# A transformer block with linear attention: the key bias moves from TensorE to VectorE, and key/value tiles move in TensorE's order

### What is the reference?

```python
feature = lambda u: elu(u) + 1.0                      # = exp(min(u, 0)) + relu(u)
q = feature(x @ Wq.T + bq)
k = feature(x @ Wk.T + bk)
v = x @ Wv.T + bv
KV = einsum('bhsd,bhsm->bhmd', k, v)
Z = 1.0 / (einsum('bhsd,bhd->bhs', q, k.sum(axis=2)) + 1e-06)
attn = einsum('bhsd,bhmd,bhs->bshm', q, KV, Z)
x = layernorm(x + attn @ Wo.T + bo)
h = layer_norm(x, ln1_g, ln1_b)
h = gelu(h @ ternary(w1).T + b1)                      # 256 -> 1024
h = layer_norm(h, ln2_g, ln2_b)
out = layernorm(x + h @ ternary(w2).T + b2)           # 1024 -> 256
```

### What was edited?

Before, ScalarE made exp(-relu(1 - M)) from the PSUM tile M, which held the key with bias and one added, and VectorE took the maximum of both. After, VectorE adds the bias to the rows in PSUM and writes the key to SBUF, which frees the bank; ScalarE makes exp(min(k, 0)) and relu(k) from it, with one relu more than before; GpSimd adds the two. The bias matmul is gone. TensorE does tiles 0, 1 and 2 of the keys and values among the attention tiles, and tile 3 behind the turnings of gelu; the last tile of `feed_2` comes after the turning of attn. VectorE adds tile 3's bias ahead of z. GpSimd sums tile 3 between its two powers. The cut diff:

```diff
 # TensorE, project_kv: no bias matmul; sum_state waits for k_made
-                        pe.matmul(M[bank][:], xt[:, ec, t * P:t * P + P], w[:, ec], start=(k == 0), stop=False)
+                        mm = pe.matmul(M[bank][:], xt[:, ec, t * P:t * P + P], w[:, ec], start=(k == 0),
+                                       stop=(k == 3 * EC - 1))
                         k += 1
-                pe.matmul(M[bank][:, 0:E], ones_r[:], bk_parts[:], start=False, stop=True).then_inc(m_filled, 1)
+                mm.then_inc(m_filled, 1)
 # TensorE, half(h)
                 attend(h, 1, tu)
-                if h.n >= 2:
-                    feed_2(h.ahead(-2), NT - 1, mu)
+                if near:
+                    project_kv(1, mu)
                 attend(h, 2, tu)
                 attend(h, 3, tu)
                 attn_drained = tu.first + tu.k
                 if near:
-                    project_kv(1, mu)
+                    project_kv(2, mu)
...
                     turn(tu, [(t, attn[:, t, c * P:c * P + P]) for t in range(NT)])
                 a_turned = tu.first + tu.k
+                if h.n >= 2:
+                    feed_2(h.ahead(-2), NT - 1, mu)
...
                 if near:
-                    for t in range(2, NT):
-                        project_kv(t, mu)
-                    kv_drained = mu.first + mu.k
-                    sum_state(h.ahead(2), first_keys_drained, range(0, 2))
+                    project_kv(3, mu)
+                    sum_state(h.ahead(2), range(0, 2))
 # ScalarE
+            def exp_keys(h, t, u):
+                act.wait_ge(m_drained, u + 1)
+                after(act, k_made, h.at(NT, t - 1))
+                act.activation(exp_k[:, t % 2], k_sb[:, t], ACT.Relu, scale=-1.0).then_inc(relu_k_made, 1)
                 act.wait_ge(relu_k_made, h.at(NT, t + 1))
+                act.activation(k_sb[:, t], k_sb[:, t], ACT.Relu)
                 act.activation(exp_k[:, t % 2], exp_k[:, t % 2], ACT.Exp, scale=-1.0).then_inc(exp_k_made, 1)
 # VectorE
-            def make_k(h, t, mu):
+            def key_rows(h, t, mu):
                 _, bank = mu.take()
-                dve.wait_ge(exp_k_made, h.at(NT, t + 1))
-                dve.tensor_tensor(k_sb[:, t], exp_k[:, t % 2], M[bank][:, 0:E], ALU.max).then_inc(m_drained, 1)
+                dve.wait_ge(v_taken, h.at(NT, t + 1))
+                dve.tensor_tensor(k_sb[:, t], M[bank][:, 0:E], bk_all[:], ALU.add).then_inc(m_drained, 1)
 # VectorE, half(h)
                     first_half_step(1)
+                if near:
+                    key_rows(h.ahead(2), 3, mu)
                 make_z(h)
                 for t in (2, 3):
...
-                    if near:
-                        make_k(h.ahead(2), t, mu)
 # GpSimd
+            def make_k(h, t):
+                pool.wait_ge(exp_k_made, h.at(NT, t + 1))
+                pool.tensor_tensor(k_sb[:, t], exp_k[:, t % 2], k_sb[:, t], ALU.add).then_inc(k_made, 1)
...
                 pool.tensor_tensor(r1[:, 1], var1[:, 1], minus_half[:], ALU.pow).then_inc(r1_made, 1)
+                if h.n < NH - 2:
+                    make_k(h.ahead(2), 3)
                 pool.tensor_tensor(r1[:, 0], var1[:, 0], minus_half[:], ALU.pow).then_inc(r1_made, 1)
...
             def half(h):
+                if h.n < NH - 2:
+                    for t in range(3):
+                        make_k(h.ahead(2), t)
                 power1(h)
```

More of the change, by code:

```diff
@@ L134, in block_kernel @@
         ones = sb("ones", [P, P])
-        ones_r = sb("ones_r", [P, P], F32R)
         head_mask = sb("head_mask", [P, HB, HD])
@@ L160, in block_kernel @@
         b1_lo = sb("b1_lo", [P, HC])
-        bk_parts = sb("bk_parts", [P, E], F32R)
-        bk_last = sb("bk_last", [2, E])
-        row_sign = sb("row_sign", [2, 1])
+        bk_all = sb("bk_all", [P, E])
         bv_all = sb("bv_all", [P, E])
@@ L236, in block_kernel @@
         wo_raw = y2[:, 0, 0:EC, :]
-        bk_row = y2[0:2, 1, NT - 1, :]
         w1_raw = g[:, 0:4, :].rearrange("p a s -> p (a s)")
@@ L263, in block_kernel @@
         exp_k_made = sem("exp_k_made")
+        v_taken = sem("v_taken")
+        k_made = sem("k_made")
         state_summed = sem("state_summed")
@@ L355, in _ @@
             pool.memset(ones[:], 1.0).then_inc(setup_made, 1)
-            pool.memset(f32(ones_r[:]), 1.0).then_inc(setup_made, 1)
-            pool.memset(f32(bk_parts[:]), 0.0).then_inc(setup_made, 1)
             pool.memset(minus_half[:], -0.5).then_inc(setup_made, 1)
@@ L361, in _ @@
             pool.memset(head_mask[:], 1.0).then_inc(setup_made, 1)
-            pool.wait_ge(setup_made, 7)
+            pool.wait_ge(setup_made, 5)
             pool.affine_select(out=ident[:], in_=ident[:], compare_op=ALU.not_equal, fill=1.0, base=0,
@@ L367, in _ @@
                                pattern=[[-HD, HB], [0, HD]], channel_multiplier=1).then_inc(setup_made, 1)
-            pool.wait_ge(setup_made, 9)
+            pool.wait_ge(setup_made, 7)
             pool.affine_select(out=head_mask[:], in_=head_mask[:], compare_op=ALU.is_ge, fill=0.0, base=HD - 1,
@@ L379, in rows_plus_bo @@
                 rows.then_inc(x_bo_made, 1)
+            def make_k(h, t):
+                pool.wait_ge(exp_k_made, h.at(NT, t + 1))
+                pool.tensor_tensor(k_sb[:, t], exp_k[:, t % 2], k_sb[:, t], ALU.add).then_inc(k_made, 1)
+            for t in range(NT):
+                make_k(Half(0), t)
+            for t in range(NT):
+                make_k(Half(1), t)
             pool.wait_ge(rows_loaded, 48)
@@ L529, in project_kv, with sum_state @@
                     for xt, w in ((xt_hi, wkv_hi), (xt_lo, wkv_hi), (xt_hi, wkv_lo)):
-                        pe.matmul(M[bank][:], xt[:, ec, t * P:t * P + P], w[:, ec], start=(k == 0), stop=False)
+                        mm = pe.matmul(M[bank][:], xt[:, ec, t * P:t * P + P], w[:, ec], start=(k == 0),
+                                       stop=(k == 3 * EC - 1))
                         k += 1
-                pe.matmul(M[bank][:, 0:E], ones_r[:], bk_parts[:], start=False, stop=True).then_inc(m_filled, 1)
-            def sum_state(h, kv_drained, tiles=range(NT)):
+                mm.then_inc(m_filled, 1)
+            def sum_state(h, tiles=range(NT)):
                 if h.par == 0 and h.n >= 2 and 0 in tiles:
                     pe.wait_ge(kv_made, (h.n // 2) * 2 * EC + 2 * EC * h.lap)
-                pe.wait_ge(m_drained, kv_drained)
+                pe.wait_ge(k_made, h.at(NT, tiles[-1] + 1))
                 for t in tiles:
@@ L619, in _ @@
                 project_q(Half(0), c, fu)
-            pe.wait_ge(prep, PREP_BK)
             pe.wait_ge(w_lo_made, 2)
@@ L629, in _ @@
             project_q(Half(1), 1, fu, at_hi, at_lo)
-            sum_state(Half(0), NT)
+            sum_state(Half(0))
             for t in range(NT):
@@ L640, in _ @@
             mm.then_inc(t_filled, 1)
-            sum_state(Half(1), 2 * NT)
+            sum_state(Half(1))
             assert tu.k == T_PRO and mu.k == M_PRO and fu.k == F_PRO
@@ L677, in half @@
                 if near:
-                    project_kv(1, mu)
-                    first_keys_drained = mu.first + mu.k
+                    project_kv(2, mu)
                 pe.wait_ge(t_drained, attn_drained)
@@ L708, in half @@
                 if near:
-                    sum_state(h.ahead(2), kv_drained, range(2, NT))
+                    sum_state(h.ahead(2), range(2, NT))
                 pe.wait_ge(t_drained, h_turned)
@@ L814, in exps_q, with take_values @@
                 act.activation(exp_q[:, c], exp_q[:, c], ACT.Exp, scale=-1.0).then_inc(exp_q_made, 1)
-            def keys_values(h, t, mu):
+            def take_values(h, t, mu):
                 u, bank = mu.take()
@@ L819, in keys_values @@
                 act.activation(v_sb[:, t, :, 0:P], M[bank][:, E:2 * E].rearrange("p (c m) -> p c m", c=EC),
[L820 to L823, removed]
+                               ACT.Identity).then_inc(v_taken, 1)
+                return u
+            def exp_keys(h, t, u):
+                act.wait_ge(m_drained, u + 1)
+                after(act, k_made, h.at(NT, t - 1))
+                act.activation(exp_k[:, t % 2], k_sb[:, t], ACT.Relu, scale=-1.0).then_inc(relu_k_made, 1)
                 act.wait_ge(relu_k_made, h.at(NT, t + 1))
+                act.activation(k_sb[:, t], k_sb[:, t], ACT.Relu)
                 act.activation(exp_k[:, t % 2], exp_k[:, t % 2], ACT.Exp, scale=-1.0).then_inc(exp_k_made, 1)
+            def keys_values(h, t, mu):
+                exp_keys(h, t, take_values(h, t, mu))
             def make_gelu(h, j, fu):
@@ L849, in _ @@
             act.dma_start(vec[:], vectors).then_inc(vec_loaded, 16)
-            act.dma_start(bk_row, bk.rearrange("(a e) -> a e", a=1).to_broadcast([2, E])).then_inc(bk_loaded, 16)
+            act.dma_start(bk_all[:], bk.rearrange("(a e) -> a e", a=1).to_broadcast([P, E])).then_inc(bk_loaded, 16)
             act.wait_ge(setup_made, SETUP)
@@ L879, in half @@
```

(41 more changed lines are left out.)

### What did one profiled run look like?

The page is one execution under the profiler, slowest core; times in us unless marked ns, Lnnn a source line. Parts: engine busy times, 40 slices in busy tenths (PEclk is TensorE's granted clock), DMA queues, the critical chain, the costliest instruction groups (busy, mean ns, idle before and its releaser), DMA issues.

```text
span 626.9 us, 12096 instructions
## 1 busy us (share of the span) xinstructions
PE 593.8 (95%) x3878; PEld 528.9 (84%) x3878; DVE 525.3 (84%) x1335; ACT 385.3 (61%) x657; POOL 387.6 (62%) x557
## 2 busy tenths in 40 slices
PE   5896999999999999999999999999999999989795
PEld 4785689998989899898989989898989989887685
DVE  5867687879998789888898789987898799877796
ACT  5643747667684757757574776768475675505462
POOL 1405217459394857849395775939576693964883
PEclk9998999999999999999999999999999999998798
DMA  7401110010302020020202011020200101000002
GB/s 293 170 1 35 33 35 6 31 35 2 101 1 100 0 71 30 19 82 0 100 0 100 0 59 41 0 100 0 100 0 35 36 1 68 0 35 2 33 2 102
DMA packets 8385, 29.09 MB, mean 46 GB/s; under 512 B 1058, under 2 KB 1444, under 8 KB 8100
## 3 DMA queue, kind: packets, MB, share of 16 engines
q1 hardware_dynamic: 8208, 28.71, 13.0%
q10 hardware_dynamic: 148, 0.02, 0.0%
HBM read 20.33 MB, written 8.39 MB: 46 GB/s over the span
## 4 chain that ended last, share of the span: by engine, by line
PE 80%; DVE 9%; POOL 5%; DMA 2%; issue 1%; ACT 1%; SPq 1%; ACTq 0%; POOLq 0%; DVEq 0%
PE M L609 17%; PE F L591 16%; PE T L506 12%; PE M L530 12%; PE T L569 6%; PE F L518 6%; PE T L557 4%; PE state L543 4%; DMA xt_raw<-in_x_turned 2%; DVE g_lo L1097 1%; PE M L532 1%; DVE st L1046 1%; POOL x_e L409 1%; POOL mean_rows L405 1%; DVE st L1023 1%
## 5 line engine op out<-in xcount | busy, mean ns | idle before, releaser
L832 ACT ACTIVATE g<-F,b_all,step 128x512 f32<-128x512 f32 x128 | 99.6, 778 | 63.2 <-PE F L591 62.7
L1097 DVE SCALAR_TENSOR_TENSOR g_lo<-g,vec,g_hi 128x512 fp32r<-128x512 f32 x128 | 115.8, 906 | 21.7 <-ACT g_hi L837 20.8
L609 PE MATMUL M<-w_t,g_hi 128*128 128x256 f32 x496 | 125.8, 291 | 2.9 <-DVE g_lo L1097 1.9
L609 PE MATMUL M<-w_t,g_lo 128*128 128x256 f32 x496 | 122.8, 283 | 0.0
L591 PE MATMUL F<-at_hi,w_t 128*128 128x512 f32 x256 | 107.1, 418 | 0.0
L591 PE MATMUL F<-at_lo,w_t 128*128 128x512 f32 x256 | 101.3, 396 | 0.0
L434 POOL TENSOR_TENSOR r<-var,minus_half 128x4 f32<-128x4 f32 x16 | 17.5, 1091 | 134.5 <-DVE var L1055 134.5
L609 PEld LDWEIGHTS M<-w_t,g_hi 128*128 128x128 f32 x496 | 94.4, 190 | 4.9 <-DVE g_lo L1097 2.3
L609 PEld LDWEIGHTS M<-w_t,g_lo 128*128 128x128 f32 x496 | 94.7, 191 | 1.1
L1023 DVE BATCH_NORM_STATS2 st<-T 128x6 f32<-128x512 f32 x128 | 87.3, 686 | 4.6 <-PE T L506 4.6
L837 ACT ACTIVATE g_hi<-g,vec 128x512 fp32r<-128x512 f32 x128 | 89.7, 713 | 0.0
(11 more groups left out here) (168 smaller groups left out, 1475.5 us busy)
## 6 DMA issues: line engine op xcount, KB each, us to landing
xt_raw<-in_x_turned SPq DMA_DIRECT2D x16, 512.0 KB, 3.8
x_bo<-in_x SPq DMA_DIRECT2D x16, 512.0 KB, 3.4
out<-y SPq DMA_DIRECT2D x15, 512.0 KB, 2.9
g<-in_w SPq DMA_DIRECT2D x2, 1024.0 KB, 9.4
attn<-in_wkv SPq DMA_DIRECT2D x1, 512.0 KB, 5.6
out<-y SPq DMA_DIRECT2D x2, 256.0 KB, 2.0
y<-in_wq SPq DMA_DIRECT2D x1, 256.0 KB, 2.8
y<-in_wo SPq DMA_DIRECT2D x1, 256.0 KB, 12.9
```

What stands on the lines that cost most here:

```text
L609: mm = pe.matmul(rows[:, 0:E], part[:, h.par, j, t * P:t * P + P], w2_t[:, j], start=(j == 0 and part is g_hi), stop=(j == HC - 1 and part ...
L832: act.activation(g[:, j], F[bank][:], ACT.Gelu, scale=step[:, 0:1], bias=b1_all[:, j:j + 1]).then_inc(gelu_made, 1)
L1097: dve.scalar_tensor_tensor(g_lo[:, h.par, j], g[:, j], vcol("g2", j), f32(g_hi[:, h.par, j]), ALU.mult, ALU.subtract).then_inc(g_lo_made, 1)
```

### How fast was the old version?

| what | value |
|---|---|
| time, median of 3 runs | 628.62 us (628.16 to 628.87) |
| profiled execution, its own time | 628.64 us |
| its span | 626.9 us |
| mean granted TensorE clock | 0.984 |
| busy: TensorE | 593.8 us (95%), 3878 matmuls |
| busy: VectorE | 525.3 us (84%) |
| busy: ScalarE | 385.3 us (61%) |
| busy: GpSimd | 387.6 us (62%) |
| chain that ended last | PE 80%, DVE 9%, POOL 5%, DMA 2% |

### Did it help?

Change in run time: +3.7%.

The changed kernel takes 651.89 us (651.31 to 652.74) against 628.87 us in the same session: ratio 1.0368, 95% interval 1.0352 to 1.0384, or 23.0 us more. The profiled execution has a span of 650.2 us at a mean granted clock of 0.985.

A forecast was written before the change was run, and what follows sets the result against it. TensorE was taken to bound the steady halves: +1.5 - 0.48 = +1.0 us per half, +12 us over twelve halves, about 1.5 us given back by prologue and first two halves; 628.6 + 12 - 1.5, about 639 us, range 629 to 645.

The forecast's parts named there:

- The wait for z: TensorE, between output projection and turning z: 5.2 us until z is ready against 3.72 of cover, 1.5 us waited per half.
- The saving of 0.48 us per half: TensorE's chain in each half: four bias matmuls removed, 0.12 us each, counted in full.
- The net: Each steady half: +1.5 us of waiting for z less 0.48 us of bias matmuls, +1.0 us.
- twelve halves: The late halves that still prepare keys: +1.0 us each, +12 us together.
- The prologue: Ahead of the first half: with the first two halves, not bound by TensorE alone, it gives back 1 to 2 us.
- Idle engines make the sums free: ScalarE's extra relu and GpSimd's four sums fall into time those engines idle, so nothing on the path.
- The way to the other side: VectorE reaches z earlier, the wait all but vanishes, 64 bias matmuls are saved whole: 621 us; chance of faster 0.13.

### Why was the prediction right in its direction and wrong in its size?

The forecast was 639 us, range 629 to 645, slower with a chance of 0.81. The kernel took 651.9 us.

**The main cause.** Between the output projection and the turning of z TensorE lost one key/value tile of its own work, while VectorE's in-order work there grew by the bias of key 3. TensorE has 3.7 us to do there and can turn z only 5.2 us after the projection, so it waits 1.48 us per half and loses 0.32 in starting again; four bias matmuls of 0.12 us are all that the change saves. The new order alone, with the old arithmetic, took 646.0 us against 629.2, so 17 of the 23 us appear without any of the new arithmetic; the other 6 arise ahead of the first half (below). With z computed for 16 of 256 columns the changed kernel fell to 645.6 us: z took 0.49 us less, and so did the wait. With 1.0 us more of TensorE's work moved ahead of z, nothing left out, it fell to 646.0 us and the wait to 0.48.

**The wait for z was right.** It was forecast as 5.2 - 3.72 = 1.5 us, and the trace has 1.48. So was its path: tile 3 was to be filled 2.83 us after the output projection and its bias added by about 3.8, and the trace has 2.84 and 3.79. The saving of 0.48 us per half was right too: the old chain listed each bias matmul at 0.12 us.

**The restart was missing.** The net was put at +1.0 us per half, with nothing for starting again, and twelve halves were counted. The chain shows 1.19 us for z's turning after the wait and 0.87 without one, and the halves grew by 1.34 us each. Between the z turnings of halves 2 and 8 alone that is 8.0 us where 6.0 were forecast. In all twelve (z's turnings of halves 1 and 13 are 8.3 and 24.4 us later than before) it is 16.1 us where 12 were forecast; the rest of the program behind them gave 1.1 back. The Trainium skill, "TensorE: Matmul & The Clock Gate", section "Single matmul latency", gives a single warm bf16 matmul a latency of (398 + N) / 2.4 ns; from that an estimate for one of 128 columns is 0.22 us. The same page, section "Step-by-step: what each phase is for", says that an isolated matmul can't hide its drain and one in a stream does. This kernel's turnings are fp32, and what the restart cost in the trace, 0.32 us, is more than that whole estimate, so the measurement decides.

**The prologue had the wrong sign.** Together with the first two halves it was forecast to give back 1 to 2 us, and ScalarE's extra relu and GpSimd's sums were given nothing on the path, as they fall into idle time. Up to z's turning in the second half 8.3 us were lost, and 6.4 of them stand before the first half, which starts at 42.46 us instead of 36.07. Of these 6.4, 2.1 us come before any key: TensorE's first matmul starts at 9.59 us instead of 7.48, since the first tokens reach ScalarE 2.1 us later. Why they do was not tested; the copy of the key bias to all partitions, which the new arithmetic needs, is the rival that no run excludes. The other 4.3 us arise in making the first keys: a key now goes through VectorE, ScalarE, and GpSimd one after the other, and the first tiles come 1.93 us apart; TensorE waits 1.89 us for GpSimd's last sum, and the sum of the state behind that wait runs at a low clock, 3.52 us instead of 2.03. The kernel with the new order and the old arithmetic starts its first half at 35.08 us, and all eight kernels with the new arithmetic, whatever their order, at 41.7 to 42.7, so this loss comes with the new arithmetic and its bias copy. This term is the larger part of the miss. In the profiled executions, +23.3 us against a forecast of +10.5, it makes up 9.8 us (8.3 lost instead of 1.5 gained), and the twelve halves 4.1.

**"Idle engines make the sums free" held only by virtue of the order.** In the steady halves of the change no wait of TensorE for a key sum is seen. With the new arithmetic and the old order the kernel took 671.0 us: no wait for z, but 1.7 us for the key sums, as keys 2 and 3 reach GpSimd late. A busy share of 62% says nothing of when the engine must answer. The way to the other side that was named, 621 us if VectorE reached z early enough, was not seen in any run.

The z wait cannot be removed by its semaphore alone: with y1 turned in place of z the changed kernel took 655.6 us, and TensorE waited 1.56 us at the next turning for a PSUM bank that VectorE drains behind z.

### What carries over to other kernels?

When the bounding engine's work is moved, compute the cover on both sides of each hand-over: what it has left to do there against what the other engine's queue, in order, has to do; a wait costs its length and the restart. A cheaper operation with a longer path through more engines needs its input earlier, and making room for that may cost more than it saved; look at the prologue separately, where nothing hides the path. And after taking one wait away, look for the next thing that the same queue releases (here a PSUM bank) before calling the wait the cause.

### What did the runs show of the hardware that was not expected?

- TensorE's clock fell after waits of less than 2 us, but not after each of them. In the changed kernel TensorE did only 16 matmuls of 2 columns between 35.1 and 39.28 us, with waits of 0.36 and 1.89 us around them, and then the granted clock was 0.55 from 39.3 to 42.8 us, near the lower of its two levels (1.2 of 2.4 GHz), and the 16 matmuls of the state sum took 3.52 us, against 2.03 at full clock in the kernel before. The windows of the profile:

```profile
28.00:39.30 11.30, 8.70 (x47) 6.51 (x45) 8.13 (x18) 7.36 (x19) 2.98 (x5) 1.00 0.15 48
39.30:42.80 3.50, 3.50 (x17) 3.50 (x18) 0.00 (x0) 0.00 (x0) 3.50 (x6) 0.55 0.00 0
```

  The columns are the stretch, its length, busy time of PE, PEld, DVE, ACT and POOL, then the granted clock. The Trainium skill, "TensorE: Matmul & The Clock Gate", section "What's actually happening", says that "the default state is throttled, and activity releases the throttle"; the trace agrees, as the clock fell behind that stretch of little work and was back at 0.95 from 42.8 to 45.0 us. In the kernel with the new arithmetic and key/value tile 2 beside tile 3 (701.7 us) it was 0.54 from 318.0 to 321.7 us in a steady half, after a wait of 1.69 us. In the one with the new arithmetic in the old order a wait of 1.69 us was followed by 0.59 (303 to 306 us) in one half, and waits of 1.71 by 1.00 in the halves before and after it. The wait for z of 1.48 us in the changed kernel did not lower it: 1.00 over the whole half.
- Four VectorE instructions on 16 columns took 0.88 us and on 256 columns 1.37: a sixteenth of the columns saved only a third of the time.
- The 128 KB copy of the key bias to all partitions went along with a later start: the load of the first tokens was issued at 1.25 us in both kernels, but they reached ScalarE at 7.06 us instead of 4.95. No run tested the copy alone.
